# A mixture-of-experts kernel with attention: three pairs of expert rows loaded in the token stage, into a buffer shared with attention tiles

## The diff under test

The ring xt and its semaphores become persistent, so that they exist in both stages. The tiles pr, pT and kpair become views of xt's memory. At the end of the token stage, once the scatters have landed, SyncE loads both tiles of the first three pairs into xt; in the expert stage it starts with the fourth pair, and ScalarE's queue issues no row loads. In sizes, tiles and arithmetic nothing else differs.

```diff
@@ -47,6 +47,8 @@
     PAD_ID = T * TOP_K
     RY = 6
     SOON = 6
+    RX = 6
+    AHEAD = 3
     Q = HD ** -0.5
     WPIECE = 4
     NWP = E // WPIECE
@@ -83,6 +85,8 @@
         word_list = sbuf(persist, "word_list", [1, WORDS], I32)
         alive = sbuf(persist, "alive", [P, NL], F32)
         pad_to = sbuf(persist, "pad_to", [P, NL], F32)
+        xt = sbuf(persist, "xt", [P, RX, 2, ROW], U16)
+        xt_in = [sem(f"xt_in{i}") for i in range(RX)]
         ready_at = sbuf(persist, "ready_at", [1, 2], I32)
 
         LOADS = ((0, 2), (2, 8), (8, 16), (16, 24), (24, 32))
@@ -143,10 +147,13 @@
             cdup = [sbuf(phase, f"cdup{i}", [P, 2, D], F32) for i in range(RINGC)]
             xn = [sbuf(phase, f"xn{i}", [P, D], F32) for i in range(2)]
             qT = sbuf(phase, "qT", [P, KT, P], F32)
-            kpair = sbuf(phase, "kpair", [P, KT * 2, 2, S], F32)
             sc = [sbuf(phase, f"sc{i}", [P, HEADS, S], F32) for i in range(2)]
-            pr = [sbuf(phase, f"pr{i}", [P, HEADS * S], F32) for i in range(2)]
-            pT = sbuf(phase, "pT", [P, HEADS // 2, P], F32)
+            held = xt[:, :, :, :].rearrange("p b t r -> p (b t r)").bitcast(F32)
+            n_pr, n_pT, n_k = HEADS * S, HEADS // 2 * P, KT * 2 * 2 * S
+            assert 2 * n_pr + n_pT + n_k <= RX * ROW
+            pr = [held[:, i * n_pr:(i + 1) * n_pr] for i in range(2)]
+            pT = held[:, 2 * n_pr:2 * n_pr + n_pT].rearrange("p (c n) -> p c n", n=P)
+            kpair = held[:, 2 * n_pr + n_pT:2 * n_pr + n_pT + n_k].rearrange("p (c a s) -> p c a s", a=2, s=S)
             vpair = sbuf(phase, "vpair", [P, 2, HEADS // 2, 2, HD + 1], F32)
             nmr2 = sbuf(phase, "nmr2", [P, 2], F32)
             nmax = [sbuf(phase, f"nmax{i}", [P, HEADS], F32) for i in range(2)]
@@ -373,9 +380,13 @@
                     while loaded < 6 * NWP:
                         stage_load(sp, loaded)
                         loaded += 1
+                    sp.wait_ge(lists_made, 1)
                     sp.wait_ge(zeros_out, 16 * E)
                     for b in range(XR):
                         sp.wait_ge(scat[b], 16 * TOP_K * len(range(b, NT, XR)))
+                    for i in range(2 * AHEAD):
+                        row = nc.sync.value_load(row_list[0:1, i:i + 1], min_val=0, max_val=E * EROWS - P)
+                        sp.dma_start(xt[:, i // 2, i % 2, :], xg[bass.ds(row, P), :]).then_inc(xt_in[i // 2], 16)
 
                 @block.tensor
                 def _(pe):
@@ -1106,8 +1117,7 @@
                         scatter(j)
 
         with ExitStack() as phase:
-            RX, RI, RC = 6, 12, 6
-            xt = sbuf(phase, "xt", [P, RX, 2, ROW], U16)
+            RI, RC = 12, 6
             xt16 = xt[:, :, :, :].bitcast(F16)
             xt32 = xt[:, :, :, :].bitcast(F32)
             xT = [sbuf(phase, f"xT{i}", [P, 2, 4, P], F16) for i in range(2)]
@@ -1127,7 +1137,6 @@
             hT_ps = [psum(phase, f"hT_ps{i}", [P, 1024], F16) for i in range(2)]
             y_ps = [psum(phase, f"y_ps{i}", [P, 2, D], F32) for i in range(2)]
 
-            xt_in = [sem(f"xt_in{i}") for i in range(RX)]
             yb_out = [sem(f"yb_out{i}") for i in range(RY)]
             yl_in = [sem(f"yl_in{i}") for i in range(RC)]
             xT_made, xT_lo, xT_hi, gu_made, sg_done, h_done, hh_done, hl_done = (sem(n) for n in (
@@ -1144,13 +1153,13 @@
             with nc.Block(no_gpsimd_drain=True) as block:
                 @block.sync
                 def _(sp):
-                    for q in range(PAIRS):
+                    for q in range(AHEAD, PAIRS):
                         b = q % RX
                         if q >= RX:
                             sp.wait_ge(xT_made, 2 * (q - RX + 1))
                             sp.wait_ge(h_done, 2 * (q - RX + 1))
                             sp.wait_ge(ids_done, q - RX + 1)
-                        for t in range(2 if q >= 3 else 1):
+                        for t in range(2):
                             row = nc.sync.value_load(row_list[0:1, 2 * q + t:2 * q + t + 1], min_val=0, max_val=E * EROWS - P)
                             sp.dma_start(xt[:, b, t, :], xg[bass.ds(row, P), :]).then_inc(xt_in[b], 16)
                     for i, ranks in enumerate((slice(0, SOON), slice(SOON, TOP_K))):
@@ -1261,9 +1270,6 @@
                         nc.scalar.activation(hT[b][0:INTER, :, :, :].rearrange("p t a n -> p (t a n)"),
                                              hT_ps[b][0:INTER, 0:4 * P], ACT.Copy).then_inc(hT_done, 1)
 
-                    for q in range(3):
-                        row = nc.scalar.value_load(row_list[0:1, 2 * q + 1:2 * q + 2], min_val=0, max_val=E * EROWS - P)
-                        act.dma_start(xt[:, q, 1, :], xg[bass.ds(row, P), :]).then_inc(xt_in[q], 16)
                     rows_turned(0)
                     for q in range(PAIRS + 1):
                         if q < PAIRS:
```

## The computation

```python
HEADS, TOP_K = 16, 8
def attention(q, k, v):            # 64 sequences of 64 tokens, 256 features; causal; k and v are the context
    scores = where(causal, einsum('bhqd,bhkd->bhqk', qh, kh) / sqrt(16), -10000.)
    return einsum('bhqk,bhkd->bhqd', softmax(scores), vh)

def ffn(hidden, gate_w, w_gate, w_up, w_down):     # 32 experts, 256 -> 96 -> 256
    x = hidden.reshape(-1, 256)                    # 4096 tokens
    P = T * K;  C = 2 * (P // E)
    w, sel = top_k(softmax(x @ gate_w), 8);  w = w / sum(w)
    order = argsort(sel.reshape(-1))               # (token, rank) pairs sorted by expert
    slot_pair = ...                                # up to C slots for each expert
    xg = x_pad[t_slot].reshape(E, C, 256)
    g = einsum('ech,ehi->eci', xg, w_gate);  u = einsum('ech,ehi->eci', xg, w_up)
    y = einsum('eci,eih->ech', silu(g) * u, w_down)
    return zeros.at[t_slot].add(w_slot[:, None] * y)

x = x + tanh(g_xattn) * attention(layernorm(x), ctx, ctx)
x = x + tanh(g_ffn) * ffn(layernorm(x), ...)
```

## Where the time went without the edit

| | before |
|---|---|
| median of 3 runs | 875.65 us (874.5 to 879.54) |
| profiled execution, its own time | 878.03 us |
| its span in the profile | 875.5 us |
| TensorE busy, share of the span | 698.7 us, 80% |
| VectorE | 695.8 us, 79% |
| ScalarE | 581.9 us, 66% |
| GpSimd | 540.5 us, 62% |
| mean granted TensorE clock | 0.817 |

### Its profile

How to read it: one execution, slowest core, us unless ns; L and a number is a source line. 1 busy time by engine, 2 the same in 40 slices (tenths; PEclk the granted TensorE clock), 3 DMA queues, 4 the chain that set the end, 5 groups by cost and what they waited for, 6 DMA issues and landing times.

```text
span 875.5 us, 27120 instructions
## 1 busy us (share of the span) xinstructions
PE 698.7 (80%) x7439; PEld 552.6 (63%) x7439; DVE 695.8 (79%) x2174; ACT 581.9 (66%) x1504; POOL 540.5 (62%) x597
## 2 busy tenths in 40 slices
PE   3877776766666765467999999999999999968766
PEld 2665665555555554215877877778888787747544
DVE  8779989999766666674888888888888888857866
ACT  5799887987888887444777777777777777750000
POOL 4166777777776567751777777677777777770000
PEclk9995556555566555557999999999999999988999
DMA  8657777777445445665777777777777777798997
GB/s 233 191 187 254 247 242 244 257 257 246 161 165 173 153 140 165 194 199 145 220 221 224 218 222 223 217 220 219 228 226 228 227 219 224 222 363 325 423 419 318
DMA packets 138605, 202.62 MB, mean 231 GB/s; under 512 B 50656, under 2 KB 114144, under 8 KB 135136
## 3 DMA queue, kind: packets, MB, share of 16 engines
q1 hardware_dynamic: 107312, 118.61, 45.6%
q0 software_dynamic: 26112, 77.63, 23.7%
q10 hardware_dynamic: 5040, 4.66, 1.6%
HBM read 114.07 MB, written 86.77 MB: 229 GB/s over the span
## 4 chain that ended last, share of the span: by engine, by line
PE 42%; DMA 6%; DVE 4%; issue 2%; ACT 0%; DVEq 0%; SPq 0%
PE gu_ps L1186 20%; PE y_ps L1207 10%; PE xT_ps L1175 7%; DMA yl<-ytab 6%; PE hT_ps L1197 4%; PE y_ps L1233 1%; DVE yv L1346 1%; DVE xs L1353 1%; DVE ysum L1351 1%; DVE ysum L1348 1%; DVE yb L1326 0%; DMA xt<-xg 0%; ACT hb L1255 0%; DVE hf L1311 0%; DVE xT L1293 0%
## 5 line engine op out<-in xcount | busy, mean ns | idle before, releaser
L1364 POOL DMA_INDIRECT ytab<-yb,ids x288 | 279.5, 970 | 112.6 <-issue 82.8
L1070 POOL DMA_INDIRECT xg<-xrow,slots x256 | 247.5, 967 | 96.5 <-issue 74.0
L1186 PE MATMUL gu_ps<-wgu,xT 128*128 x1728 | 192.2, 248 | 8.7 <-issue 2.0
L1186 PEld LDWEIGHTS gu_ps<-wgu,xT 128*128 128x128 f16 x1728 | 128.8, 97 | 68.8 <-issue 46.5
L599 ACT ACTIVATE pr<-sc,nmax 128x64 f32<-128x64 f32 x512 | 125.4, 338 | 0.6 <-DVE nmax L745 0.6
L1207 PE MATMUL y_ps<-wdn,hT 96*128 x864 | 118.3, 272 | 0.1
L1255 ACT ACTIVATE hb<-hf,wfac 128x192 f16<-128x192 f32 x144 | 65.5, 455 | 69.6 <-DVE hf L1311 69.6
L1311 DVE SCALAR_TENSOR_TENSOR hf<-gu_ps,xt,sg 128x96 f32<-128x96 f32 x288 | 83.0, 313 | 21.0 <-issue 20.5
L1326 DVE COPY yb<-y_ps 128x512 f32<-128x512 f32 x144 | 98.3, 683 | 0.9 <-PE y_ps L1207 0.9
L1175 PE MATMUL xT_ps<-identh,xt 128*128 128x128 f16 x1152 | 88.7, 220 | 5.3 <-DMA xt<-xg 5.3
L1242 ACT ACTIVATE xT<-xT_ps 128x512 f16<-128x512 f16 x144 | 85.9, 596 | 10.4 <-PE xT_ps L1175 7.2
(11 more groups left out here) (192 smaller groups left out, 1101.7 us busy)
## 6 DMA issues: line engine op xcount, KB each, us to landing
xt<-xg SPq DMA_DIRECT2D x285, 152.0 KB
yl<-ytab SPq DMA_DIRECT2D x26, 1024.0 KB, 13.2
cdup<-in_ctx_dram SPq DMA_DIRECT2D x64, 128.0 KB, 3.9
stage<-in_L_ffn_w_gate_dram SPq DMA_DIRECT2D x16, 384.0 KB
stage<-in_L_ffn_w_up_dram SPq DMA_DIRECT2D x16, 384.0 KB
stage<-in_L_ffn_w_down_dram SPq DMA_DIRECT2D x16, 384.0 KB
xg<-zrow SPq DMA_DIRECT2D x32, 152.0 KB
ytab<-yb,ids POOLq DMA_INDIRECT x288
```

What stands on the lines that cost most here:

```text
L1070: nc.gpsimd.indirect_dma_start(xg, bass.IndirectOffsetOnAxis(ap=slots[b][:, j % 2, c:c + 1], axis=0), xrow[:, j % XR, :], None).then_inc(s ...
L1186: last = nc.tensor.matmul(gu_ps[b][:, t * GU:(t + 1) * GU], xT[b][:, t, src + half, :], wgu[:, part, half, bass.ds(at, GU)], start=(i == 0 ...
L1364: nc.gpsimd.indirect_dma_start(ytab_all, bass.IndirectOffsetOnAxis(ap=ids[q % RI][:, t:t + 1], axis=0), yb[r][:, t, :], None).then_inc(yb_ ...
```

## On the chip

The kernel needs nearly the same time, 0.38% less.

| | before | with the change |
|---|---|---|
| median of 10 runs each, taken side by side | 876.95 us (874.5 to 879.54) | 873.94 us (871.31 to 875.81) |
| ratio, 95% interval | | 0.9962 [0.9943, 0.998] |
| profiled execution, its own time | 878.03 us | 871.87 us |
| its span | 875.5 us | 869.4 us |

The ratio is 3.3 us off 876.95, with an interval of 1.8 to 5.0. The two profiled executions differ by 6.2 us, about twice that, since the one of before is near the top of its spread and the one after near the bottom of its own. So the profile is read here for durations between two events of one stretch, not for the difference of the spans.

What follows compares the result with a forecast made beforehand. The bound was taken to be the hand-over between stages, TensorE waiting for the first expert rows. At most 4.1 us, less 0.3 for TensorE's code and 0.3 for SyncE, left 3.5: 875.65 - 3.5 = 872.1 us, range 869.8 to 875.2.

Steps and rivals of the forecast that it cites:

- What bounds the place of the change: Between token and expert stage: TensorE, 5.29 us idle, waits for the first expert rows, whose issue and landing take 2.8 us.
- The six issues fill SyncE's wait of 6.7 us almost exactly: At the token stage's end: six row loads cost SyncE some 6.6 us, about 1.1 each, inside its wait.
- The other deduction: At the expert stage's start: 0.3 us taken off the gain for the start of TensorE's own code.
- The clock's rise would come earlier together with the work: Early expert stage: the clock, granted at 0.50 until 404 us and 0.97 afterwards, rises earlier as the work does.
- The gain stays to the end: Expert stage: TensorE is its limit, 5.29 of 6 us busy, so the 3.5 us gained are kept.
- The way to no gain: Stage boundary: issues overrun SyncE's wait or slow the last weight load, and the clock rises at its old moment; about 876 us.
- The likeliest case: Whole kernel: time within 0.5% of before, chance 0.60; the gain was put at 0.4%.

## Afterwards

### Why the prediction was right

**The cause.** The change gains 3.3 us (ratio 0.9962, interval 0.9943 to 0.998) because the time from the last VectorE split of the token stage to TensorE's first transposes of expert rows (the hand-over) shrank from 4.45 to 1.27 us. Before, the first row load was issued only after all engines had met at the end of the token stage, and TensorE stood idle for 5.29 us until it had landed; now the loads land under the last splits. With the buffers moved as in the change but the loads left where they were, that time was 4.22 us and the kernel as fast as before (ratio 0.9999, interval 0.9984 to 1.0014): the early loads are the cause, the shared memory only makes room for them.

**What bounds the place of the change** was said to be the hand-over between two blocks, with TensorE waiting for DMA. That held. The Trainium skill, page "DMA: Bandwidth & Descriptors", section "Rules for kernel authors", advises to issue a DMA early, compute, and wait on its semaphore late. The traces agree: from issue to use the first load took 2.8 us before, and nobody waits for it now.

**The six issues fill SyncE's wait of 6.7 us almost exactly** was the step that mattered most for the size, and it held with a small miss. The prediction put the six at 6.6 us, about 1.1 for each. They took 7.3 us, 6.32 of them from the first issue on and 1.0 before it, in which SyncE reads the first row number. So SyncE left the block 0.75 us after VectorE, which was put at 0.3. With four issues instead of six the hand-over was 0.40 us: 0.87 us were lost to SyncE. The other deduction, 0.3 us for the start of TensorE's code, was not there: with SyncE early, TensorE began 0.02 us after GpSimd. Of the 4.05 us that could be had (4.45 - 0.40) the forecast took 3.5, the trace shows 3.18. That the two are so near is in part luck: 0.3 us too much taken off for TensorE and some 0.6 too little for SyncE offset each other in part.

**The clock's rise would come earlier together with the work**: it did. It reached full speed about 4.5 us after TensorE's first transposes before and 4.4 us after them with the change, and first to fourth transposes took 8.32 and 8.29 us. The Trainium skill, page "TensorE: Matmul & The Clock Gate", section "What's actually happening" of Part 1, says that throttled is the default state and that activity releases it. By that rule the rise follows the start of the work, not a fixed moment, and the traces before and after agree. It did not follow at the same distance everywhere: in the one trace with a single pair loaded ahead it came 8.5 us after the first transposes.

**The gain stays to the end**, as TensorE limits the expert stage. Supported by the times: the gains of one, two, three and six pairs read at the fourth transposes (2.0, 3.8, 3.0 and -3.7 us) each lie inside the interval of the measured time (2.2, 3.2, 3.3 and -3.6 us). The profiles by themselves can't show it: from the fourth transposes to the end of the span they have 467.4 us before, 466.3 with the change and 465.1 to 469.6 with the other four kernels, a spread larger than any of the gains. That it is TensorE which carries the gain through was argued and not tested.

**The way to no gain** had three parts: issues running over SyncE's wait, a slower last weight load, and a clock that rises at its old moment. With the change only the first showed, at 0.75 us. The last weight load was taken up 3.77 us after its issue, against 3.62 before, and VectorE's last six pairs of splits took as long as before (7.78 us from first start to last start before, 7.79 after). That the first part is real was shown by loading six pairs ahead: SyncE then issued for 12.91 us, TensorE started 7.89 us after the last split, and the kernel took 0.41% longer than before.

**The time.** 872.1 us was forecast from 875.65, a gain of 3.5; side by side 876.95 went to 873.94, a gain of 3.0 by the medians. The likeliest case, a gain just inside half a per cent, is the one that came.

What stays open: whether two pairs ahead make a faster kernel than three. The hand-over says 0.87 us, one part in a thousand, and the times (ratios 0.9963 and 0.9962) can't tell. Rows loaded early into memory of their own, apart from the attention tiles, weren't tried, nor was one pair ahead with ScalarE free of row loads.

### What to carry to other kernels

Where a stage ends with all engines meeting, look for an engine that waits there with all its inputs for the next stage ready: here SyncE had 6.7 us, and the first loads of the next stage took 2.8 us from issue to use. Count what it can issue in that time before choosing how much to load ahead, and count the read of the first address too: six loads took 7.3 us, 1.2 for each. Four fitted (hand-over 0.40 us), six ran over by 0.75 us, and twelve made the kernel slower than it had been. Load ahead only what the next stage needs before its regular loads land: two pairs were enough here, and the third brought nothing. And keep the first loads of a stage away from an engine that has work of its own waiting: with one pair ahead, ScalarE's two row loads held up its copy of the first pair, and TensorE with it.

### What the runs showed of the hardware that was not expected

Issuing two loads kept ScalarE from its own work. With one pair loaded ahead it still issued one tile of the second and of the third pair at the start of the expert stage, and began its copy of the first pair 2.36 us after TensorE's first transposes instead of 1.05 us. TensorE stood idle for it, and its second transposes came 1.0 us later.

In that trace the delay cost nearly twice its length. The clock was still at 0.50; it reached full speed 8.5 us after the first transposes instead of 4.4 to 4.5 us, and 0.8 us more went into matmuls at the lower clock. That the wait is what put off the rise is argued from this one execution and not shown.

The issue of a load counted where a block ends. SyncE needed 12.91 us for twelve row loads of one 128-row tile each, 1.14 us from one to the next, reading the row number included, and the block waited for that. The Trainium skill, page "DMA: Bandwidth & Descriptors", section "Issuing engines are not separate DMA queues", says that issuing from several engines saves only the sequencer's time, usually small beside the DMA itself. Here it is two fifths of the 2.8 us from issue to use, and when it ends a block it is the part that is paid.
